# Feed-forward branch of a fused image-text block: 46 gaps in place of 41, results read at the head of the next gap

## What was changed

The branch gets 46 gaps. On VectorE the row maxima and the division by the row sums move to a new `fine_first`, ahead of the scan's pass, and the maxima are those of the scores that TensorE made one gap earlier. ScalarE's softmax exponentials, maxima copies, av copies and sum inversions move likewise to the head of the next gap. The scaling by the reciprocal standard deviation gets a gap of its own behind the variance. The first two centrings use banks 3 and 4, the squares get an SBUF tile of their own, the third head group's av and sums go to banks 0 and 1, and in small sequences the second and third fc2 both follow the first one's addition (banks 0 and 1 again). The first residual goes to `cen` in place of `res`, the bias of the mixer's normalisation is added to `h` ahead of it, and `out_proj` is cut into three calls at gaps 35, 1 and 3. The loads of text and the stores change places in the queue.

```diff
-        sq_f = hid[0:CH, 0:2, :]
+        sq_f = sb("sq_f", [CH, 2, T])[:, :, :]
...
-        CENTRE_GAPS = (5, 7, 32)
-        VAR_GAPS = (6, 8, 33)
-        QK0_GAP = 9
-        V_GAPS = (9, 10, 10)
-        Q_GAPS = (11, 12)
+        RESIDUAL_GAP = 4
+        CENTRE_GAPS = (5, 8, 35)
+        VAR_GAPS = (6, 9, 36)
+        SCALE_GAPS = (7, 10, 37)
+        CENTRE_BANKS = (3, 3, 0)
+        QK0_GAP = 11
+        V_GAPS = (11, 12, 12)
+        Q_GAPS = (13, 14)
...
-        SLOT_GAP = 10
-        MAX_GAPS = (13, 18, 24)
-        AV_GAPS = (19, 25, 28)
-        SUM_GAPS = (20, 26, 28)
-        NORM_GAPS = (21, 27, 29)
-        PROJ_GAP = 30
-        FC1_GAPS = (34, 35)
-        GELU_GAP = 36
-        FC2_GAPS = (37, 38)
-
-        VARIANTS = [(CH, 2, (0, 1)), (CH, 1, (2,)), (C // 3, 1, (0,))]
+        SLOT_GAP = 12
+        MAX_GAPS = (15, 20, 26)
+        AV_GAPS = (21, 27, 30)
+        SUM_GAPS = (22, 28, 31)
+        NORM_GAPS = (24, 30, 33)
+        AV_BANKS, SUM_BANKS = (4, 4, 0), (4, 4, 1)
+        PROJ_GAP = 33
+        FC1_GAPS = (38, 39)
+        GELU_GAP = 40
+        FC2_GAPS = (41, 42)
+        LAST = 45 - 2 * GAPS
+
+        VARIANTS = [(CH, 2, (0, 1)), (CH, 1, (0,)), (C // 3, 1, (1,))]
...
-            if d == 0 and gap <= 4 and e is not None:
+            if d == 0 and gap <= LAST and e is not None:
...
-                wait(sp, h2_ready, at(ago(b, 1), 1, 0))
+                wait(sp, h2_tmp, at(ago(b, 1), 2, 0))
...
-                if e is not None:
-                    store(e[0])
                 if a is not None:
                     load_txt(a)
                 read_half(b, 5)
+                if e is not None:
+                    store(e[0])
...
-            def f_centre_mm(x, ready, value):
+            def f_centre_mm(bank, x, ready, value):
                 pe.wait_ge(ready, value)
                 for o in range(2):
                     for i in range(2):
-                        mm = pe.matmul(f_ps[0:CH, o, 0:T], centre_w[:, int(i != o), :], x[:, i, :],
+                        mm = pe.matmul(f_ps[0:CH, bank + o, 0:T], centre_w[:, int(i != o), :], x[:, i, :],
...
-                else:
-                    pe.wait_ge(o_norm, at(f, GROUPS, g))
...
-                        mm = pe.matmul(f_ps[32 * r:32 * r + 32, 4, 0:T], v_s[:, k, hd * 2 * HD:(hd + 1) * 2 * HD],
+                        mm = pe.matmul(f_ps[32 * r:32 * r + 32, AV_BANKS[g], 0:T], v_s[:, k, hd * 2 * HD:(hd + 1) * 2 * HD],
...
-                if v == 2:
+                if v > 0:
                     pe.wait_ge(mlp_added, at(f, 2, 2))
...
             def fine_early(f, small, gap):
 
-                if gap == 40 and small:
-                    fc2_mms(f, small, 2, (0,))
-                if gap == 3:
-                    out_proj(f, (UNITS - 1,))
+                if gap == FC2_GAPS[1] + 2 and small:
+                    fc2_mms(f, small, 1, (0,))
                 if gap in CENTRE_GAPS:
                     j = CENTRE_GAPS.index(gap)
-                    f_centre_mm(*[(res, r_ready, at(f, 1, 1)), (h2[parity(f)], h2_ready, at(f, 1, 1)),
+                    f_centre_mm(CENTRE_BANKS[j],
+                                *[(cen, r_ready, at(f, 1, 1)), (h2[parity(f)], h2_ready, at(f, 1, 1)),
                                   (res, x3_step, uneven(f, small, 2, 5, 5 if small else 2))][j])
...
-                if gap in AV_GAPS:
-                    av(f, AV_GAPS.index(gap))
-                if gap in SUM_GAPS[:2]:
-                    spread_sums(f, SUM_GAPS.index(gap))
-                if gap == PROJ_GAP:
-                    proj(f, small)
...
             def fine_late(f, small, gap):
                 if gap == V_GAPS[0]:
                     v_mms(f, 0)
+                if gap in AV_GAPS:
+                    av(f, AV_GAPS.index(gap))
...
-                if gap == SUM_GAPS[2]:
-                    spread_sums(f, 2)
+                if gap in SUM_GAPS:
+                    spread_sums(f, SUM_GAPS.index(gap))
+                if gap == PROJ_GAP:
+                    proj(f, small)
                 if gap in FC1_GAPS:
                     fc1_mms(f, small, FC1_GAPS.index(gap))
-                if gap == FC2_GAPS[0] and not small:
-                    fc2_mms(f, small, 0, (0,))
-                if gap == FC2_GAPS[1]:
-                    fc2_mms(f, small, 0, (0, 1) if small else (1,))
-                if gap == FC2_GAPS[1] + 1 and small:
-                    fc2_mms(f, small, 1, (0,))
+                if gap in FC2_GAPS:
+                    fc2_mms(f, small, 0, (FC2_GAPS.index(gap),))
+                if gap == FC2_GAPS[1] + 2 and small:
+                    fc2_mms(f, small, 2, (0,))
+                if gap == 1:
+                    out_proj(f, (3, 4))
+                if gap == 3:
+                    out_proj(f, (UNITS - 1,))
...
-                        if (d, gap) == (1, GAPS - 4):
-                            out_proj(b, range(UNITS - 2))
-                        if (d, gap) == (1, GAPS - 3):
-                            out_proj(b, (UNITS - 2,))
+                        if (d, gap) == (1, GAPS - 1):
+                            out_proj(b, (0, 1, 2))
...
-                act.activation(o_s[:, g, :], f_ps[:, 4, 0:T], ACT.Copy).then_inc(av_copied, 1)
+                act.activation(o_s[:, g, :], f_ps[:, AV_BANKS[g], 0:T], ACT.Copy).then_inc(av_copied, 1)
...
+            def fine_first(f, gap):
+                if 0 <= gap - 1 - SLOT_GAP < len(SLOTS):
+                    kind, g, t = SLOTS[gap - 1 - SLOT_GAP]
+                    if kind == "t":
+                        softmax_exp(f, g, t)
+                if gap - 1 in MAX_GAPS:
+                    maxima_copy(f, MAX_GAPS.index(gap - 1))
+                if gap - 1 in AV_GAPS:
+                    av_copy(f, AV_GAPS.index(gap - 1))
+                if gap - 1 in SUM_GAPS:
+                    invert_sums(f, SUM_GAPS.index(gap - 1))
...
-                if gap in AV_GAPS:
-                    av_copy(f, AV_GAPS.index(gap))
-                if gap in SUM_GAPS[:2]:
-                    invert_sums(f, SUM_GAPS.index(gap))
...
-                    squares(f_ps[0:CH, 0:2, 0:T], sq_f, f_cen, at(f, 3, j + 1), f_sq)
+                    bank = CENTRE_BANKS[j]
+                    squares(f_ps[0:CH, bank:bank + 2, 0:T], sq_f, f_cen, at(f, 3, j + 1), f_sq)
...
-                if 0 <= gap - SLOT_GAP < len(SLOTS):
-                    kind, g, t = SLOTS[gap - SLOT_GAP]
-                    if kind == "t":
-                        softmax_exp(f, g, t)
...
-                if gap in MAX_GAPS:
-                    maxima_copy(f, MAX_GAPS.index(gap))
-                if gap == SUM_GAPS[2]:
-                    invert_sums(f, 2)
...
             def step(b, f, e, a):
                 for d in range(2):
                     for gap in range(GAPS):
+                        for ending in endings(d, gap, f, e):
+                            fine_first(ending[0], ending[2])
...
             def residual(f):
                 dve.wait_ge(out_mm, at(f, 1, 1))
-                wait(dve, out_ready, at(f, 1, 0))
-                dve.tensor_tensor(res[:, :, :], f_ps[0:CH, 3:5, 0:T], xn[parity(f)][:, :, :], ALU.add)\
+                dve.tensor_tensor(cen[:, :, :], f_ps[0:CH, 3:5, 0:T], xn[parity(f)][:, :, :], ALU.add)\
                     .then_inc(r_ready, 1)
-
-            def add_mixer(f):
-
-                dve.wait_ge(f_y, at(f, 4, 1))
                 wait(dve, out_stored, at(ago(f, 1), 16, 0))
                 for i in range(2):
-                    dve.scalar_tensor_tensor(out=h2[parity(f)][:, i, :], in0=cen[:, i, :],
-                                             scalar=feat_s[:, i, P_LNG:P_LNG + 1], in1=h[parity(f)][:, i, :],
-                                             op0=ALU.mult, op1=ALU.add).then_inc(h2_tmp, 1)
+                    dve.tensor_scalar(h2[parity(f)][:, i, :], h[parity(f)][:, i, :], feat_s[:, i, P_LNB:P_LNB + 1],
+                                      None, ALU.add).then_inc(h2_tmp, 1)
+
+            def add_mixer(f):
+
+                dve.wait_ge(f_y, at(f, 4, 1))
                 dve.wait_ge(h2_tmp, at(f, 2, 2))
                 for i in range(2):
-                    a = dve.tensor_scalar(h2[parity(f)][:, i, :], h2[parity(f)][:, i, :], feat_s[:, i, P_LNB:P_LNB + 1], None, ALU.add)
+                    a = dve.scalar_tensor_tensor(out=h2[parity(f)][:, i, :], in0=cen[:, i, :],
+                                                 scalar=feat_s[:, i, P_LNG:P_LNG + 1], in1=h2[parity(f)][:, i, :],
+                                                 op0=ALU.mult, op1=ALU.add)
                 a.then_inc(h2_ready, 1)
...
-                    add_gated(2, 0, 1, fin_step)
...
-                    add_gated(0, 0, 2, fin_step)
+                    add_gated(1, 0, 2, fin_step)
...
+            def fine_first(f, gap):
+                if 0 <= gap - 1 - SLOT_GAP < len(SLOTS):
+                    kind, g, t = SLOTS[gap - 1 - SLOT_GAP]
+                    if kind == "s":
```

(70 more changed lines are left out.)

## The computation

```python
h = tok(x)                                  # 16x16 patches @ W + position
h = concatenate([h, txt], axis=1)
h = h + mixer(layernorm(h))                 # two selective scans (forward, backward), gated,
                                            # out_proj, residual inside, layernorm
h = h + ffn(layernorm(h))

def ffn(x):
    nl, ns = ln(x[:16]), ln(x[16:])
    x = x + concatenate([attn(nl, 12, C),
                         sum(g[i] * attn(ns, 12 // a[i], C // a[i]) for i in range(3))])
    nl2, ns2 = ln(x[:16]), ln(x[16:])
    return x + concatenate([mlp(nl2, C),
                            sum(g[i] * mlp(ns2, C // a[i]) for i in range(3))])

def attn(x, heads, ch):
    q, k, v = x @ w_qkv                     # the first `heads` of 12 heads of 16
    o = softmax(q @ k.T / 4) @ v
    return (o @ w_proj + b_proj) * first(ch)

def mlp(x, ch):
    return (gelu((x * first(ch)) @ w1 + b1) @ w2 + b2) * first(ch)
```

## Where the time went without the edit

| | before |
|---|---|
| median of 3 runs | 6239.66 us (6232.26 to 6243.73) |
| profiled execution, time and span | 6226.78 us, 6225.0 us |
| TensorE matmul busy | 4535.1 us (73%) |
| TensorE weight load busy, beside the matmuls | 2538.8 us (41%) |
| VectorE busy | 4946.1 us (79%) |
| ScalarE busy | 3184.2 us (51%) |
| DMA, share of 16 engines | 66.2% |
| mean granted TensorE clock | 0.781 |
| chain that ended last | TensorE 40%, VectorE 31%, issue 17%, ScalarE 9% |

### One profiled run, no edit

The page is one execution under the profiler, slowest core; times in us unless marked ns, Lnnn a source line. Parts: engine busy times, 40 slices in busy tenths (PEclk is TensorE's granted clock), DMA queues, the critical chain, the costliest instruction groups (busy, mean ns, idle before and its releaser), DMA issues.

```text
span 6225.0 us, 69654 instructions
## 1 busy us (share of the span) xinstructions
PE 4535.1 (73%) x23852; PEld 2538.8 (41%) x23852; DVE 4946.1 (79%) x3712; ACT 3184.2 (51%) x6914; POOL 1.5 (0%) x9
## 2 busy tenths in 40 slices
PE   4677777777777777777777777777777777777777
PEld 2344434444343444434344443444344444444433
DVE  4988888888888888888887778877787878778771
ACT  2555555555455455555555555555554545555542
POOL 0000000000000000000000000000000000000000
PEclk7788877878777787777788877787787877788775
DMA  5877767767766776776686666666656666666740
GB/s 133 198 181 176 163 157 168 165 148 166 173 156 157 169 171 141 177 165 154 158 184 150 142 161 155 148 146 150 158 134 154 144 159 156 141 153 143 164 108 2
DMA packets 182837, 953.78 MB, mean 153 GB/s; under 512 B 26557, under 2 KB 76157, under 8 KB 84042
## 3 DMA queue, kind: packets, MB, share of 16 engines
q1 hardware_dynamic: 182442, 948.83, 66.2%
HBM read 888.14 MB, written 60.60 MB: 152 GB/s over the span
## 4 chain that ended last, share of the span: by engine, by line
PE 40%; DVE 31%; issue 17%; ACT 9%; DMA 2%; DVEq 1%; SPq 0%; ACTq 0%; POOL 0%; POOLq 0%
DVE hs L1077 9%; DVE hs L1066 6%; DVE neg_max L1171 5%; PE f_ps L636 5%; PE f_ps L682 4%; DVE hs L1083 3%; PE f_ps L551 3%; PE y_ps L475 3%; PE f_ps L671 3%; PE f_ps L624 3%; PE a_ps L511 3%; PE f_ps L560 3%; PE a_ps L521 2%; PE f_ps L576 2%; PE f_ps L593 2%
## 5 line engine op out<-in xcount | busy, mean ns | idle before, releaser
L1077 DVE TENSOR_TENSOR_SCAN hs<-decay,hs 128x2192 f32<-128x2192 f32 x384 | 1810.5, 4715 | 0.1
L831 ACT ACTIVATE decay<-decay,a_cols 128x273 f32<-128x273 f32 x3072 | 1377.8, 511 | 0.4
L1066 DVE TENSOR_TENSOR hs<-hs,b_ps 128x2192 f32<-128x2192 f32 x384 | 929.6, 2421 | 17.5 <-DMA hs<-dtu_rows 17.5
L1083 DVE TENSOR_TENSOR hs<-hs,c_s 128x2192 f32<-128x2192 f32 x384 | 933.6, 2431 | 7.7 <-issue 7.7
L511 PE MATMUL a_ps<-xn,w_in_s 96*128 96x274 f32 x1536 | 535.0, 478 | 244.8 <-ACT xi L854 171.6
L1171 DVE TENSOR_REDUCE neg_max<-f_ps 92x4 f32<-92x1096 f32 x288 | 371.6, 1290 | 355.3 <-PE f_ps L616 355.3
L923 ACT ACTIVATE hid<-f_ps 92x1096 f32<-92x1096 f32 x288 | 311.2, 1081 | 667.0 <-PE f_ps L624 666.6
L475 PE MATMUL y_ps<-hs,y_pick 128*32 128x274 f32 x6144 | 546.7, 483 | 33.3 <-DVE hs L1083 33.3
L511 PEld LDWEIGHTS a_ps<-xn,w_in_s 96*128 96x128 f32 x1536 | 326.2, 226 | 435.8 <-ACT xi L854 225.7
L624 PE MATMUL f_ps<-hid 32*92 32x274 f32 x1536 | 185.8, 562 | 379.5 <-ACT hid L923 202.6
L576 PE MATMUL f_ps<-cen,w_qk_s 96*128 96x274 f32 x768 | 284.2, 512 | 146.0 <-DVE cen L1109 111.2
(11 more groups left out here) (147 smaller groups left out, 6049.0 us busy)
## 6 DMA issues: line engine op xcount, KB each, us to landing
decay<-dt_rows SPq DMA_DIRECT2D x384, 1096.0 KB, 8.5
hs<-dtu_rows SPq DMA_DIRECT2D x384, 1096.0 KB, 12.4
dt_rows<-dt SPq DMA_DIRECT2D x192, 137.0 KB, 9.2
dtu_rows<-dtu SPq DMA_DIRECT2D x192, 137.0 KB, 9.4
xp<-in_patches SPq DMA_DIRECT2D x32, 588.0 KB, 16.7
out<-h SPq DMA_DIRECT2D x32, 205.5 KB, 10.9
h<-in_txt SPq DMA_DIRECT2D x32, 57.8 KB, 2.9
w_in_s<-in_w_in SPq DMA_DIRECT2D x1, 1152.0 KB
```

Source lines behind the costliest of these rows:

```text
L831: e = act.activation(dec[:, k, t], dec[:, k, t], ACT.Exp, scale=a_cols[:, d * IC + u, TILES * half + k:TILES * half + k + 1])
L1066: dve.tensor_tensor(x[:, :, :], x[:, :, :], b_ps[:, 0:T].unsqueeze(1).broadcast_to([128, TILES, T]), ALU.mult).then_inc(dbu_done, 1)
L1077: dve.tensor_tensor_scan(i, a, i, 0.0, ALU.mult, ALU.add).then_inc(scan_done, 1)
L1083: dve.tensor_tensor(x[:, :, :], x[:, :, :], c_s[d][:, :].unsqueeze(1).broadcast_to([128, TILES, T]), ALU.mult).then_inc(hc_done, 1)
```

## On the chip

Faster: a run takes 8.3% less time than it did.

The kernel takes 5718.08 us (median of 3 runs, 5713.9 to 5727.32) against 6239.66 us: a ratio of 0.9168 (95% interval 0.9146 to 0.9191), or 522 us less. The profiled execution has a span of 5725.5 us and a mean granted TensorE clock of 0.799 (before 0.781).

What follows compares the result with a forecast made beforehand. VectorE was taken to bound the kernel in part (busy 4946 of 6225 us), the rest nearly all waits for TensorE or ScalarE. 6240 - 490 credited + 15 for the drain = 5765 us, between 5490 and 6080.

Steps and rivals of the forecast that it cites:

- the credit by readers: One gap between maker and reader covers most of the waits for row maxima, sums' inverses and reciprocal deviations, 813 us.
- the fc2 sums: The two fc2 waits, 279 us, get a gap; perhaps a third stays or returns elsewhere in small sequences.
- The credit of 45%: Of 1092 us of VectorE's waits, about 490 us credited as gain, since TensorE's backlog in a gap still reaches VectorE.
- the five waits: VectorE's waits for row maxima (355.3 us), sums' inverses (273.8), reciprocal deviations (184.0) and fc2 (234.0 and 45.3).
- The drain: At the kernel's end, it grows by five gaps, an estimated 15 us more.
- The rival: TensorE's crowded first ten gaps delay the scan in small steps, returning 813 us: about 6300 us; slower had chance 0.08.
- TensorE's share: TensorE's busy share of the time after the change, put at about 79%.

## Review

### Why the prediction was right in its sum and wrong in its reason

The forecast was 5765 us (5490 to 6080), faster; 5718 us was measured, a gain of 522 us where 475 was forecast.

**Main cause.** The gain is VectorE's idle time, 1279 us before and 781 us after, with VectorE's work unchanged (4946 and 4945 us). Two thirds of it come from the rest of the change, which puts the branch's work into other gaps and banks, and one third from reading results later: with every reader put back into its maker's gap (which leaves 44 of the 46 gaps) the changed kernel took 5894 us, so 345 us stay without late reading and 176 us hang on it. The 345 us come from the second half of the step: in gaps 14 to 35 VectorE was idle about 16 us in every step before, 1.6 to 2.3 us with the readers put back, and 2.7 to 3.6 us in the changed kernel, while gaps 0 to 13 lose about 3 us a step without the late readers. That places act is shown on the kernel before: with av, out_proj and the third division with its projection moved and nothing else, its gaps 14 to 35 fell from about 16 to 6.2 (large sequences) and 7.8 us (small ones), though its first gaps then lost most of that.

**What bounds the kernel** was read rightly: VectorE, by way of waits for TensorE and ScalarE. The Trainium skill, Perfetto Trace Analysis, Identifying the Most-Contended Engine, takes the occupancy of VectorE as a fair measure of its nearness to the roofline. Here that occupancy rose from 79% to 86%, with the work unchanged. On the chain that ended last TensorE still has the largest share (40% before, 37% after; VectorE 31% and 36%).

**The step that failed** is the credit by readers. The prediction gave a wait to the distance of its reader: 355 us of row maxima, 274 us of division and 184 us of scaling were each to shrink because one gap now lies between maker and reader. (The division stood one gap behind its sums already.) The row maxima's wait did fall, to 186 us, but not for that: with the maxima alone put back behind the scan's pass the kernel took 5717 us, the same, with a wait of 222 us, and with all readers put back their wait was 165 us. Its largest part, 162 us at the third head group's first maxima, fell to 37 us because the scores moved. In gap 19 TensorE had 24 av matmuls (2.97 us) and the sum of states (2.05 us) ahead of them; two gaps later there is no sum of states, and the av matmuls ran at 2.4 GHz in 1.60 us where they had run at 1.2 GHz. On the kernel before, moving av alone by one gap took 87 us off. The division did not shrink as a whole either: the third head group's wait, 253 us, went to 0, with the readers put back too, and a new one of 142 us (110 with the readers put back) came up at the second group.

The scaling's wait shows the other half of the error: waits don't add up. With the scaling alone put back, its wait rose from 12 to 197 us, and the time stayed (5726 us), since other waits shrank. That the time came out the same is partly luck: a step with a large sequence became 4.0 us longer and one with a small sequence 4.7 us shorter, so the late reader helps the first and costs the second.

**What came nearest** are the fc2 sums: 279 us of waits, of which about two thirds were to go. They fell to 59 us, and with their two free gaps taken away alone (TensorE's later fc2 matmuls of small sequences then come a gap earlier too) the kernel took 5839 us, so they bring 121 us. That is most of the third that late reading is worth.

**The credit of 45%** was a guess at what TensorE's backlog would keep, and the gain came out near it, 522 of 1092 us (48%). That nearness is luck in good part: the five waits themselves fell by 672 us, new ones took some of it back, and two thirds of the gain need no late reader.

**The drain** was put at 15 us more for its five extra gaps. From the end of the last scan pass to the end of the span it took 181 us before (6044.3 to 6225.0) and 172 us after (5553.5 to 5725.5): 9 us less.

**The rival**, crowded first gaps that give back the gain, was partly there: new waits for the means and for out_proj (69 and 62 us) stand in those gaps, and small sequences still idle 14 us there. It did not come near the gain. The kernel before with av, out_proj and the third division with its projection moved, and no longer branch, shows how it can: its gaps 0 to 13 got 6 to 7 us worse in each step, and it took 6157 us.

**TensorE's share** was put at 79% and is 77%, since its matmuls took 129 us less at a mean clock of 0.799 in place of 0.781.

**What stays open.** The 345 us were not split further on the changed kernel. The centring's new banks, the third group's own banks for av and sums, the squares' own tile, the moved residual and the changed order of loads and stores were not undone by themselves: with the old banks the centring would write where the longer tail of small sequences still keeps its fc2 results. (VectorE's direct waits for DMA are 42 us before and 40 us after.) So how much is the places alone is not shown; that places act is shown by av's 87 us. The division and ScalarE's readers were not put back alone either.

### What to carry to other kernels

Where two engines run fixed programs gap by gap, look first at which gaps idle and at what stands ahead of the awaited instruction on the maker's queue, and move the long work out of those gaps. A later reader may bring nothing (the row maxima here) or much (the fc2 sums with their two gaps, 121 us), so try each by itself. Don't add up waits by their releaser: take one away in an experiment and see whether the end moves. Check in the trace that a moved instruction really stands elsewhere in its queue: from the end of one gap to the head of the next can be no move at all. And before spreading TensorE's work thinner, see what runs behind it: fc1's matmuls went from 437 to 598 ns that way.

### What the runs showed of the hardware

Where work was taken away from TensorE at one place, other work became slower: in the kernel before with out_proj moved from ahead of fc1 to behind it (and av and the third division one gap later), TensorE was busy 5.14 of 8 us shortly ahead of fc1 in the step looked at, the granted clock was then 0.50 (1.2 GHz), and fc1's matmuls took 598 ns in the mean and not 437 ns, 132 us of TensorE's time in the whole kernel. In the changed kernel fc1 took 456 ns in the mean, and out_proj 411 ns against 492 ns before. The first group's 24 av matmuls took 2.97 us at a granted clock of 0.50 before and 1.60 us at 1.00 in the changed kernel.
